# Reordering the opening stage of a fused recurrent and state-space block on eight cores

**Profile.** How to read it: one execution, slowest core, us unless ns; L and a number is a source line. 1 busy time by engine, 2 the same in 40 slices (tenths; PEclk the granted TensorE clock), 3 DMA queues, 4 the chain that set the end, 5 groups by cost and what they waited for, 6 DMA issues and landing times.

```text
span 820.8 us, 32238 instructions; the slowest of 8 cores (814.2 to 820.8 us)
## 1 busy us (share of the span) xinstructions
PE 679.4 (83%) x13466; PEld 557.1 (68%) x13466; DVE 555.4 (68%) x1605; ACT 431.6 (53%) x1779; POOL 397.5 (48%) x629
## 2 busy tenths in 40 slices
PE   0788888888888888888889986888887789887688
PEld 0688777787777777787777774646555457564456
DVE  5855555555555555555556653899999898999972
ACT  1444444444444444444443332586878777778752
POOL 2766531222211222222221211289999898899970
PEclk9999999999999999999999986989999999999989
DMA  8200000000000000000000000288556463644520
GB/s 254 75 4 4 4 4 4 4 4 3 4 4 4 4 5 4 4 4 4 4 4 4 4 3 2 56 210 212 168 161 170 158 176 120 193 111 157 139 68 30
DMA packets 10406, 52.26 MB, mean 64 GB/s; under 512 B 2356, under 2 KB 4500, under 8 KB 7316
## 3 DMA queue, kind: packets, MB, share of 16 engines
q1 hardware_dynamic: 9364, 49.87, 21.3%
q10 hardware_dynamic: 896, 0.33, 0.2%
HBM read 48.49 MB, written 1.71 MB: 61 GB/s over the span
## 4 chain that ended last, share of the span: by engine, by line
PE 49%; DVE 19%; issue 11%; ACT 9%; POOL 9%; DMA 1%; SPq 0%; POOLq 0%; ACTq 0%; DVEq 0%
PE ps L1395 19%; PE ps L1403 14%; DVE arena L951 12%; PE ps L1422 6%; POOL arena L601 5%; DVE h_parts L838 5%; ACT h_terms L1064 4%; PE ps L1561 3%; ACT h_factors L1062 2%; PE ps L1438 2%; DMA arena<-wh 1%; PE ps L1488 1%; ACT ps L1193 1%; PE ps L1377 1%; POOL arena L610 1%
## 5 line engine op out<-in xcount | busy, mean ns | idle before, releaser
L1395 PE MATMUL ps<-h_parts,wh_parts 128*128 128x24 f16 x4704 | 215.3, 184 | 57.1 <-DVE h_parts L838 56.6
L1395 PEld LDWEIGHTS ps<-h_parts,wh_parts 128*128 128x128 f16 x4704 | 160.9, 96 | 95.6 <-DVE h_parts L838 95.6
L527 POOL TENSOR_SCALAR h_terms<-h_terms 128x12 f32<-128x12 f32 x196 | 49.8, 254 | 335.0 <-DVE h_terms L840 335.0
L1403 PE MATMUL ps<-h_parts,wh_parts 128*128 128x32 f16 (+1 forms) x4704 | 192.4, 180 | 0.0
L951 DVE TENSOR_TENSOR_SCAN arena<-ps,arena 128x392 f32<-128x392 f32 (+1 forms) x134 | 172.9, 1315 | 2.3 <-ACT ps L1193 0.9
L1561 PE MATMUL ps<-arena,ident 128*128 128x196 f32 (+1 forms) x512 | 154.1, 439 | 10.4 <-POOL arena L610 6.3
L1403 PEld LDWEIGHTS ps<-h_parts,wh_parts 128*128 128x128 f16 x4704 | 159.6, 96 | 0.0
L1056 ACT ACTIVATE n_factors<-ps 128x12 f32<-128x12 f32 x196 | 37.6, 192 | 212.1 <-DVE ps L799 212.1
L799 DVE TENSOR_TENSOR_SCAN ps<-rz_factors,ps 128x36 f32<-128x36 f32 (+1 forms) x392 | 85.6, 224 | 87.6 <-PE ps L1403 86.7
L1561 PEld LDWEIGHTS ps<-arena,ident 128*128 128x128 f32 x512 | 90.5, 200 | 38.9 <-issue 15.6
L972 DVE TENSOR_TENSOR arena<-arena,ps 128x784 f32<-128x784 f32 x88 | 85.4, 971 | 15.0 <-PE ps L1551 12.3
(11 more groups left out here) (225 smaller groups left out, 1070.9 us busy)
## 6 DMA issues: line engine op xcount, KB each, us to landing
wh_parts<-b_by_state SPq DMA_DIRECT2D x8, 1568.0 KB, 8.2
arena<-b_by_image SPq DMA_DIRECT2D x16, 784.0 KB, 10.6
wx_sb<-b_by_state SPq DMA_DIRECT2D x7, 1568.0 KB, 7.9
wx_sb<-wx SPq DMA_DIRECT2D x3, 576.0 KB, 15.4
arena<-wh SPq DMA_DIRECT2D x3, 576.0 KB, 13.1
z_input<-c_by_state SPq DMA_DIRECT2D x4, 392.0 KB
x_sb<-x_seq SPq DMA_DIRECT2D x3, 392.0 KB, 6.4
c_second<-c_by_state SPq DMA_DIRECT2D x3, 392.0 KB
```

Of the source, the lines that this page charges most:

```text
L1395: pe.matmul(copies(t, gate, m, LOW_COPIES)[:, :, :, S_HIGH], wh_parts[:, 1, gate, k, m * 128:(m + 1) * 128], h_parts[:, k * B:(k + 1) * B, ...
L1403: mm = pe.matmul(copies(t, gate, m, n)[:, :, :, S_LOW:S_HIGH + 1], wh_parts[:, 0, gate, k, m * 128:(m + 1) * 128], h_parts[:, k * B:(k + 1 ...
```

**Starting point.**

- measured time: 822.47 us (3 runs, 821.65 to 829.7)
- profiled execution: 822.53 us, span 820.8 us on its slowest core
- cores' spans: 814.2 to 820.8 us
- busy share of the span: PE 83%, DVE 68%, ACT 53%, POOL 48%
- first matmul of token 0: 37.62 us after the start of the span
- DMA share from 5 to 25 us: 0.95 to 1.01
- one step of the recurrence: about 2.33 us
- one emptied tile (L1035): 0.50 us
- POOL memsets L470 to L473: 24.91 to 32.21 us, without a gap

**Task.**

```python
def _gn(v, G=32, eps=1e-05):            # over positions and the channels of a group
    g = v.reshape(B_, H_, W_, G, C_ // G)
    m = jnp.mean(g, axis=(1, 2, 4), keepdims=True)
    s = jnp.var(g, axis=(1, 2, 4), keepdims=True)
    return ((g - m) / jnp.sqrt(s + eps)).reshape(v.shape)

def _L0_conv_ref(x, Wx, bx, Wh, bh, Wp):   # x: (32, 14, 14, 384), tokens are the 196 positions
    x_zrn = einsum('bnc,dc->bnd', seq, Wx) + bx
    def step(h, xz):
        h_zrn = h @ Wh.T + bh
        z = sigmoid(x_z + h_z); r = sigmoid(x_r + h_r)
        ncand = tanh(x_n + r * h_n)
        h_new = (1.0 - z) * ncand + z * h
        return (h_new, h_new)
    _, hs = jax.lax.scan(step, h0, x_zrn_t)
    return einsum('bnc,dc->bnd', hs, Wp)

x = x + _L0_conv_ref(_gn(x), ...)      # 196 steps, one after another
x = x + _L1_conv_ref(_gn(x), ...)      # four-direction selective scan, conv, gating
return x
```

**Change tried.** The weight and parameter loads are put in another order, with the six parameter loads moved from ScalarE's queue to the end of SyncE's row. The maxima of the weights leave the statistics; one stands now ahead of VectorE's normalisation and two behind it. The value 1/sqrt is formed on ScalarE as exp(-0.5 ln v). VectorE forms the shift (-mean times 1/sqrt); ScalarE normalises eight columns and VectorE four, GpSimd none. GpSimd's memsets stand ahead of its wait for the biases. ScalarE's 12 copies into `bc_w` move from the opening stage into steps of the recurrence (two in every three), and its three high weight parts stand between tiles 5, 6 and 7 of the projection instead of ahead of all tiles.

```diff
         @block.sync
-            sp.dma_start(wx_sb[:, R_GATE, :, :], wx[:, R_GATE, :, :])...
-            for g in GATES:
-                sp.dma_start(wh_sb[:, g, :, :], wh[:, g, :, :])...
-            for g in (Z_GATE, N_GATE):
-                sp.dma_start(wx_sb[:, g, :, :], wx[:, g, :, :])...
+            for weights, g in ((wh, R_GATE), (wh, Z_GATE), (wx, R_GATE), (wh, N_GATE), (wx, Z_GATE), (wx, N_GATE)):
+                tile, name = (wh_sb, "wh") if weights is wh else (wx_sb, "wx")
+                sp.dma_start(tile[:, g, :, :], weights[:, g, :, :]).then_inc(s[f"{name}_in{g}"], 16)
+            for dst, src in (
+                    (par01[:, :], par[0:128, :]), (par2[0:64, :], par[128:DI, :]), (par2[64:128, :], par[128:DI, :]),
+                    (stage[:, 0:STAGE], xproj[0:128, :]), ...):
+                sp.dma_start(dst, src).then_inc(s["params_in"], 16)
...
         @block.gpsimd
             pool.memset(neg_half[:, :], -0.5).then_inc(s["gavg_step"], 1)
-            pool.wait_ge(s["biases_loaded"], 32)
-            pool.tensor_tensor(rz_bias[:, :], ...)
-            pool.wait_ge(s["gavg_step"], 4)
-            pool.wait_ge(s["a_gn"], 9)
-            pool.tensor_tensor(grstd[:, :], gsum[:, :], neg_half[:, :], ALU.pow).then_inc(s["a_rstd"], 1)
-            for c in range(B, 2 * B):
-                if c == B:
-                    pool.wait_ge(s["a_rstd"], 1)
-                pool.tensor_scalar(xn[:, c, :], x_sb[:, c, :], gmean[:, c:c + 1], grstd[:, c:c + 1], ALU.subtract, ALU.mult
-                    ).then_inc(s["xn_ready1"], 1)
             for q in range(2):
                 pool.memset(pad01[q][:, :, :], 0.0).then_inc(s["pad_zero"], 1)
                 pool.memset(pad2[q][:, :, :], 0.0).then_inc(s["pad_zero"], 1)
             pool.memset(avg[:, :, :], 0.0).then_inc(s["avg_step"], 1)
             pool.memset(sel[:, :, :, :], 0.0).then_inc(s["sel_step"], 1)
+            pool.wait_ge(s["biases_loaded"], 32)
+            pool.tensor_tensor(rz_bias[:, :], ...)
+            pool.wait_ge(s["gavg_step"], 4)
...
         @block.vector
-            weights_max(R_GATE)
             dve.wait_ge(s["a_g1"], 1)
...
-            weights_max(Z_GATE)
             dve.wait_ge(s["a_g2"], 1)
             dve.tensor_scalar(in_tiles(gsum[:, :]), of_group(7), 1.0 / T, EPS, ALU.mult, ALU.add
                 ).then_inc(s["a_gn"], 1)
+            dve.wait_ge(s["a_rstd"], 2)
+            dve.scalar_tensor_tensor(x_shift[:, :], gmean[:, :], -1.0, grstd[:, :], ALU.mult, ALU.mult).then_inc(s["x_shift_ready"], 1)
+            weights_max(R_GATE)
+            for c in range(B):
+                dve.tensor_scalar(xn[:, c, :], x_sb[:, c, :], gmean[:, c:c + 1], grstd[:, c:c + 1], ALU.subtract, ALU.mult
+                    ).then_inc(s["xn_ready0"], 1)
+            weights_max(Z_GATE)
             weights_max(N_GATE)
             dve.wait_ge(s["wmax_step"], 4)
             dve.tensor_reduce(wmax[:, :], wmax_by_gate[:, :], AXIS.X, ALU.max).then_inc(s["wmax_step"], 1)
-            dve.wait_ge(s["a_rstd"], 1)
-            normalised(0)
             dve.wait_ge(s["wmax_row"], 1)
             dve.tensor_reduce(wmax_all[:, :], ps[0:1, 4, 128:256], AXIS.X, ALU.max).then_inc(s["wmax_step"], 1)
-            normalised(2)
...
         @block.scalar
-            (the six parameter loads)
-            act.preload_act_table_set("sigmoid_and_others")
+            act.preload_act_table_set("natural_log_exp_and_others")
...
-            act.wait_ge(s["params_in"], 16 * PARAM_LOADS)
-            (12 copies into bc_w)
-            act.wait_ge(s["wscale_step"], 7)
-            for g in GATES:
+            act.wait_ge(s["a_gn"], 9)
+            act.activation(grstd[:, :], gsum[:, :], ACT.Ln).then_inc(s["a_rstd"], 1)
+            act.wait_ge(s["a_rstd"], 1)
+            act.activation(grstd[:, :], grstd[:, :], ACT.Exp, scale=-0.5).then_inc(s["a_rstd"], 1)
+            act.wait_ge(s["x_shift_ready"], 1)
+            for k in (1, 2):
+                for c in range(k * B, (k + 1) * B):
+                    act.activation(xn[:, c, :], x_sb[:, c, :], ACT.Identity, scale=grstd[:, c:c + 1], bias=x_shift[:, c:c + 1]
+                        ).then_inc(s[f"xn_ready{k}"], 1)
+            act.preload_act_table_set("sigmoid_and_others")
+            def high_part(g):
                 act.activation(wh_parts[:, 0, g, :, :], wh_sb[:, g, :, :], ACT.Copy, scale=w_scale[:, 0:1]).then_inc(s["w_high"], 1)
...
+            HIGH_AFTER = (5, 6, 7)
             for j in range(XTILES):
+                if j in HIGH_AFTER:
+                    if j == HIGH_AFTER[0]:
+                        act.wait_ge(s["wscale_step"], 7)
+                    high_part(HIGH_AFTER.index(j))
                 keep_xproj(j)
...
                 if t % KC == KC - 1 and XTILES + t // KC < XTILES * len(XCHUNKS):
                     keep_xproj(XTILES + t // KC)
+                elif t // KC * 2 + t % KC < len(BC_COPIES):
+                    place_bc_weights(t // KC * 2 + t % KC)
```

More of the change, by code:

```diff
@@ L162, in build @@
         gsum_b = sb("gsum_b", [128, B])
+        x_shift = sb("x_shift", [128, SEQ])
         gmean = sb("gmean", [128, SEQ])
@@ L253, in build @@
             "a_exp", "a_capped", "bcw_step", "centring_step", "skip_step",
-            "st_done", "a_gn", "a_g1", "a_g2", "a_rstd", "xn_ready0", "xn_ready1", "xn_ready2",
+            "st_done", "a_gn", "a_g1", "a_g2", "a_rstd", "x_shift_ready", "xn_ready0", "xn_ready1", "xn_ready2",
             "wmax_step", "wmax_row", "wmax_spread", "wscale_step", "w_high", "w_low",
@@ L322, in build @@
         block = ctx.enter_context(nc.Block())
+        STAGE = K4 * (R + 2 * N)
         PARAM_LOADS, LATE_LOADS, FACTOR_STEPS, AVG_STEPS = 6, 8, 17, 10
@@ L331, in _ @@
                 sp.dma_start(x_sb[:, cols, :], x_seq[:, cols, :]).then_inc(s[f"x_in{k}"], 16)
-            sp.dma_start(wx_sb[:, R_GATE, :, :], wx[:, R_GATE, :, :]).then_inc(s[f"wx_in{R_GATE}"], 16)
-            for g in GATES:
-                sp.dma_start(wh_sb[:, g, :, :], wh[:, g, :, :]).then_inc(s[f"wh_in{g}"], 16)
-            for g in (Z_GATE, N_GATE):
-                sp.dma_start(wx_sb[:, g, :, :], wx[:, g, :, :]).then_inc(s[f"wx_in{g}"], 16)
+            for weights, g in ((wh, R_GATE), (wh, Z_GATE), (wx, R_GATE), (wh, N_GATE), (wx, Z_GATE), (wx, N_GATE)):
[3 more added lines that the diff above has]
+                    (par01[:, :], par[0:128, :]), (par2[0:64, :], par[128:DI, :]), (par2[64:128, :], par[128:DI, :]),
+                    (stage[:, 0:STAGE], xproj[0:128, :]), (stage[0:64, STAGE:2 * STAGE], xproj[128:DI, :]),
+                    (stage[64:128, STAGE:2 * STAGE], xproj[128:DI, :])):
+                sp.dma_start(dst, src).then_inc(s["params_in"], 16)
             sp.wait_ge(s["dt_w_clear"], 1)
@@ L454, in _ @@
             pool.memset(neg_half[:, :], -0.5).then_inc(s["gavg_step"], 1)
-            pool.wait_ge(s["biases_loaded"], 32)
-            pool.tensor_tensor(rz_bias[:, :], bx_sb[:, 0:2 * KC], bh_sb[:, 0:2 * KC], ALU.add).then_inc(s["rz_bias_ready"], 1)
-            pool.wait_ge(s["gavg_step"], 4)
-            pool.wait_ge(s["a_gn"], 9)
-            pool.tensor_tensor(grstd[:, :], gsum[:, :], neg_half[:, :], ALU.pow).then_inc(s["a_rstd"], 1)
-            for c in range(B, 2 * B):
-                if c == B:
-                    pool.wait_ge(s["a_rstd"], 1)
-                pool.tensor_scalar(xn[:, c, :], x_sb[:, c, :], gmean[:, c:c + 1], grstd[:, c:c + 1], ALU.subtract, ALU.mult
-                    ).then_inc(s["xn_ready1"], 1)
             for q in range(2):
@@ L473, in _ @@
             pool.memset(sel[:, :, :, :], 0.0).then_inc(s["sel_step"], 1)
+            pool.wait_ge(s["biases_loaded"], 32)
+            pool.tensor_tensor(rz_bias[:, :], bx_sb[:, 0:2 * KC], bh_sb[:, 0:2 * KC], ALU.add).then_inc(s["rz_bias_ready"], 1)
+            pool.wait_ge(s["gavg_step"], 4)
             SELECTIONS = [(part, kind, lo, lo + 64, img) for part in range(3)
@@ L998, in _ @@
         def _(act):
-            n56 = K4 * (R + 2 * N)
             for dst, src in ((bx_sb[:, :], bx), (bh_sb[:, :], bh)):
                 act.dma_start(dst, src).then_inc(s["biases_loaded"], 16)
[L1002 to L1006, removed]
-            act.preload_act_table_set("sigmoid_and_others")
+            act.preload_act_table_set("natural_log_exp_and_others")
             act.wait_ge(s["biases_loaded"], 32)
@@ L1013, in _ @@
                                ).then_inc(s["bias_in"], 1)
-            act.wait_ge(s["params_in"], 16 * PARAM_LOADS)
[L1015 to L1020, removed]
-                    dst = bc_w[rows, :, bc, tile, 0:96].rearrange("p k (q m) -> p k q m", q=3)[:, :, :, N * img:N * img + N]
-                    act.activation(dst, src[:, :, R + N * bc:R + N * bc + N].unsqueeze(2).broadcast_to([rn, K4, 3, N]), ACT.Copy
-                                    ).then_inc(s["bcw_step"], 1)
-                act.activation(bc_w[rows, :, img, tile, 96:96 + R], src[:, :, 0:R], ACT.Copy).then_inc(s["bcw_step"], 1)
```

(16 more changed lines are left out.)

**Estimate beforehand.** The opening stage gates the recurrence: token 0's first matmul was to move from 37.6 to 35.2 us, 2.4 us less, of which 2.2 were counted, giving 820.3 us, with 8 chances in 10 between 818.3 and 822.8 us.

**Outcome.** New time over old: 0.9961, so close to no change.

The kernel takes 819.0 us (median, 818.3 to 820.51) against 822.47 us before: a ratio of 0.9961, with a 95% interval of 0.9945 to 0.9977, or 3.2 us less by the ratio. The profiled execution took 818.38 us, with a span of 816.6 us on its slowest core, again core 1.

What follows compares the result with a forecast made beforehand.

Steps and rivals of the forecast that it cites:

- a sum of 2.4: Ahead of the recurrence: token 0's first matmul starts at 35.2 instead of 37.6 us; 2.2 us of this counted.
- the earlier variance is mostly not gained: Opening statistics: variance near 14.2 instead of 18.1 us, but 5.4 us of VectorE work keeps the last reduction near 20.4 us.
- the projection starts near 22.7 us: Projection of the first tokens: stands behind the last reduction in TensorE's program and starts about 2.3 us sooner.
- without GpSimd's normalised tiles the projection loses a wait: Projection's matmuls: wait for GpSimd's tiles until 25.02 us before; without it they start near 22.7 us, about 2.3 us sooner.
- the three high parts between the tiles make ScalarE the limit: Emptying of projection tiles: high parts, 1.2 us each, put the last tile at 34.4, inputs at 35.0, token 0 at 35.2 us.
- twelve weight copies inside the recurrence fall into idle time: Recurrence: the weight copies moved into 12 steps fall in ScalarE's idle time.
- The strongest way to the other side: Opening stage: GpSimd's memsets, 4.2 to 11.6 us, might hold up x's statistics; everything slips 4.7 us, kernel takes 825.0 us.

**Why the prediction was right in direction and range, and low on the gain.**

The prediction was 820.3 us, within 818.3 to 822.8, and the kernel takes 819.0 us. It counted 2.2 us of gain from a sum of 2.4; the ratio gives 3.2 us (1.9 to 4.5 by its interval, which holds the forecast too), and the first matmul of token 0 comes 3.6 us earlier on the mean of the cores and 3.4 us on the profiled one, where the sum had 2.4.

**The main cause.** The projection of the first tokens gets its first tile done 3.66 us earlier, and token 0 follows it. With the high weight parts in the same place, the first tile was emptied at 26.56 us with the old front of the stage and at 22.90 us with the new one: the projection starts 1.75 us earlier, and its matmuls no longer wait for GpSimd's normalised third, another 1.9 us. The largest single part is 1/sqrt as a logarithm and an exponential on ScalarE, 0.21 us each, instead of a 2.30 us power on GpSimd. With the power alone put back, token 0 came 1.9 us later and the kernel took 821.82 us. The other pieces, taken back from the changed kernel, cost 0.9 us (the high parts ahead of the tiles), 0.7 us (the old order of the weight loads together with the maxima inside the statistics) and 0.3 us (GpSimd normalising its third). These add up to 3.8 us, against 3.6 for all, but that they nearly agree proves little: the last three are each hardly larger than what runs differ by, and the pieces lean on each other. The spread of the high parts, worth 0.9 us in the new kernel, was worth nothing when put alone into the old one (token 0 at 37.65 us against 37.42). GpSimd's memsets put first, the parameter loads put last and the 12 weight copies moved into the recurrence were not taken back alone; what they are worth is open.

**Step: the earlier variance is mostly not gained, since the last reduction ends near 20.4 us as before. Wrong by 0.6 us.** The variance came early as forecast (14.1 us), and the reductions follow it; but the last one ended at 19.8 us, because four columns took 1.25 us and overlapped the reductions around them, and two reductions ran back to back in 2.61 us.

**Step: the projection starts near 22.7 us. Wrong by 1.2 us, and this is the term that was mis-sized.** It started at 21.52 us. Half is the 0.6 us above. The other half lies behind the last reduction: before, VectorE's normalised columns stood between the matmul that turns the maxima into a row and the reduction of that row, so that 20.37 to 22.73 us were spent on a chain that takes 19.80 to 21.52 us when VectorE is free. The prediction held on to the old end of this chain, although the change takes the columns out of it. The kernel before, same core:

```profile
18.25 2.30 POOL L461 TENSOR_TENSOR grstd<-gsum,neg_half 128x12 f32<-128x12 f32 x1 [10.11 <-DVE gsum L731]
...
20.37 0.16 DVE L736 TENSOR_REDUCE wmax<-wmax_by_gate 128x1 f32<-128x3 f32 x1
...
20.59 1.39 DVE L741 TENSOR_SCALAR arena<-x_sb,gmean,grstd 128x196 f32<-128x196 f32 x4
...
20.67 4.29 POOL L466 TENSOR_SCALAR arena<-x_sb,gmean,grstd 128x196 f32<-128x196 f32 x4
...
21.90 0.27 DVE L747 TENSOR_REDUCE wmax_all<-ps 1x1 f32<-1x128 f32 x1
...
22.73 0.82 PE L1377 MATMUL ps<-arena,wx_sb 128*128 128x136 f32 x2
```

The row of the maxima is reduced at 21.90 us there, 1.53 us behind the start of the reduction at 20.37, and at 20.68 us after, 0.88 us behind the one at 19.80.

**Step: without GpSimd's normalised tiles the projection loses a wait, about 2.3 us. The wait went, but taking the third from GpSimd was not what it took.** GpSimd's part was late because it began late, at 20.67 us, behind a variance at 17.95 us and the power of 2.30 us. When it normalised its third again in the changed kernel, starting at 14.8 us, token 0 came only 0.28 us later. Of the 5.9 us by which it started earlier there, 4.0 are the earlier variance and 1.9 the power.

**Step: the three high parts between the tiles make ScalarE the limit, and the placing of the inputs ends last, at 35.0 us. Half right.** ScalarE did limit the last tiles, but the placing ended at 33.0 us, and what ended last was GpSimd's split of an input of the z gate, at 34.1 us. The prediction did not count on it. Its two casts took 1.08 and 1.31 us and its first subtraction 1.48 us while VectorE made the low weight parts; with the high and so the low parts earlier, the same operations took 0.30, 0.30 and 0.45 us. The spread of the high parts gives 3.05 us at the first tile and keeps 0.9: 0.94 us go to the wait for this split, and 1.21 us are lost between the first tile and the last placed input, where the high parts now stand; the prediction did count on those. The first of them also stands, with 1.0 us, ahead of the tile that the split waits for. In the old kernel the same two losses took back all that the move gave. On the profiled core the errors add up so: the projection started 1.2 us earlier than forecast; from there to the last placed input it took 11.5 us (21.52 to 33.04) instead of the forecast 12.3, another 0.8 us; and the wait for the split took 1.0 us back (token 0 came 1.20 us behind the placing, where the forecast had 0.2). Token 0 thus came 1.0 us earlier than the forecast 35.2 us, at 34.24. The forecast is closer than its steps were, as the missed split hides half of the two errors ahead of it.

The Trainium skill, "SBUF — State Buffer", section "Who interferes with whom", says that a VectorE instruction with two SBUF inputs contends with a GpSimd instruction that reads SBUF. The trace agrees: the low parts read two tiles in SBUF, and GpSimd's casts beside them took 1.08 and 1.31 us instead of 0.30.

**Step: twelve weight copies inside the recurrence fall into idle time. Right.** The recurrence lasted 459.6 us with them and 459.9 us without.

**The strongest way to the other side, that GpSimd's memsets hold up the statistics of x. Did not happen.** The memsets ran from 4.17 to 11.47 us, and the twelve statistics beside them took 348 ns each in the median, against 347 ns before, where GpSimd ran one operation of 0.20 us in that time. That is the profiled core; on all eight the first reduction behind the statistics comes at 9.8 to 11.2 us, against 10.2 to 10.9 before.

**What the maxima did.** Taking them out of the statistics, which the prediction counted as harmless, costs 0.83 us once the recurrent weights are loaded first: with the first two put back inside, token 0 came at 33.01 us, against 33.84. The reduction then fills the wait for TensorE's average. What hurt in the kernel before was its wait of 3.42 us for a load. The order of the weight loads answers for about half of it (with the maxima inside and the old order the wait was 1.87 us on the mean of the cores, and token 0 came 1.55 us later than with the new order); the rest went with something else in the change, most likely the parameter loads, which was not tried alone.

**What to carry to other kernels.**

When an early stage gains, look at the whole chain to the next gate and reprice each link: work that stood between two links of it and is moved away gives its time back there too, and a short operation on a slow engine (a 2.3 us power on 12 values per partition) weighs as much as a large one when every engine waits for its result. Before a reduction is moved out of a chain, ask whether it waited for data or filled a wait; if it waited, load its data earlier and leave it. And when work is spread to unblock one engine, see what it will now run beside: here some two thirds of what the spread gave at the first tile was gone by token 0, part of it to the moved work itself and part to GpSimd's last split, slowed nearly threefold as the new end of the chain.

**What the runs showed of the hardware that was not expected.**

Whether GpSimd's memsets held up VectorE in the kernel before went with a third of a microsecond of timing. On cores 1 and 4 three small VectorE operations took 7.3 to 7.5 us, on the other six 0.23 to 0.37 us. Timeline of core 1, and then of core 0:

```profile
24.89 7.37 DVE L766 TENSOR_SCALAR n_factors<-n_factors,unscale 128x12 f32<-128x12 f32 x1
24.91 0.51 POOL L470 MEMSET pad<- 128x496 f32 x1
...
25.03 7.29 DVE L769 TENSOR_SCALAR z_diag<-ident,w_scale 128x128 bf16<-128x128 f32 x1
```

```profile
24.67 0.23 DVE L766 TENSOR_SCALAR n_factors<-n_factors,unscale 128x12 f32<-128x12 f32 x1
24.81 0.37 DVE L769 TENSOR_SCALAR z_diag<-ident,w_scale 128x128 bf16<-128x128 f32 x1
25.05 0.58 POOL L470 MEMSET pad<- 128x496 f32 x1
```

On core 1 the first memset started 0.16 us behind the first of the three operations (the 7.49 us one, at 24.75 us), ahead of the last, and the whole row of memsets went through, 7.3 us, before VectorE went on. On core 0 it started 0.52 us behind the first and 0.24 us behind the last, and it is the memset that is 0.07 us longer. Core 4 has the 0.16 to 0.17 us, the other five the 0.5 us. By the Trainium skill, "SBUF — State Buffer", section "Who interferes with whom", an instruction such as `tensor_scalar` in a two-port mode and GpSimd exclude each other, and "Issue order, not op shape, decides who blocks". The traces agree that the same operations are held up or not by timing alone. They do not show that the first to start goes first: by the recorded starts VectorE's first operation was ahead of the memset on all eight cores, and on two of them it still ended behind the whole row. The hold-up was hidden before, if narrowly: token 0 came at 37.6 and 38.0 us on the two cores, within the 36.5 to 38.2 us of the others. The low weight parts were late there and ran beside GpSimd's split, which took 2.9 and 2.8 us instead of 1.7, and it ended with the last placed input.

A row that shows a large effect on the profiled core, such as the 7.49 us that an operation on 12 values per partition took, is thus not the state of all cores, and it pays to read the others before it is priced.
